# Sums of w1 moved between turned tiles, and ternary weights by rounding and clipping, in an eight-core feed-forward kernel

### What is the reference?

```python
gamma1 = mean(abs(W1)); Wq1 = clip(round(W1 / (gamma1 + 1e-5)), -1, 1)     # [2048, 512]
gamma2 = mean(abs(W2)); Wq2 = clip(round(W2 / (gamma2 + 1e-5)), -1, 1)     # [512, 2048]
x = x + memory_with_convolution(ctx, layernorm(x))      # x is [4, 2048, 512]
h = relu(layernorm(x) @ Wq1.T + b1)
x = x + h @ Wq2.T + b2
```

### What was edited?

Part 6 of w1 (counted from zero) is summed by ScalarE between the turned tiles 1 and 2 and no longer behind tile 3. Part 7 goes from ScalarE to VectorE, which sums parts 7 and 8 between tiles 1 and 2, with a plain reduction that takes absolute values and leaves no sizes. For chunks 6 to 15 of w1, GpSimd multiplies by half the inverse of w1's threshold and takes the minimum with 1, writing int16, which rounds; VectorE takes the maximum with -1 and halves it. So GpSimd waits for the inverse before chunk 6. VectorE makes the inverse in two small operations behind the first chunk. For w2, ScalarE multiplies by the inverse mean and writes int16 once for each chunk, and VectorE clips.

```diff
-DVE_PARTS = ((8,), (3, 4))
+DVE_PARTS = ((7, 8), (3, 4))
-SIDE_RING = 4
+W1_SIGNS = 6
-W1_LAST_SUMS = (6, 8, 7)
+W1_LAST_SUMS = (6, 7, 8)
 GpSimd:
                 for c in range(f, f + n):
-                    nc.gpsimd.tensor_scalar(w1_q[:, c, :], w1_raw[:, c, :], 0.0, SIGN_SIZE, ALU.is_ge,
-                                            ALU.subtract).then_inc(w1_signs_made, 1)
+                    if c < W1_SIGNS:
+                        nc.gpsimd.tensor_scalar(w1_q[:, c, :], w1_raw[:, c, :], 0.0, SIGN_SIZE, ALU.is_ge,
+                                                ALU.subtract).then_inc(w1_signs_made, 1)
+                        continue
+                    pool.wait_ge(inv_gamma_ready[0], 1)
+                    nc.gpsimd.tensor_scalar(w1_whole[:, c, :], w1_raw[:, c, :], inv_gamma[:, 0, 1:2], 1.0, ALU.mult,
+                                            ALU.min).then_inc(w1_signs_made, 1)
 ScalarE:
-                nc.scalar.activation(above[:, c % SIDE_RING, :], w2_raw[:, c, :], ACT.Sign, bias=thr[:, 1, 1:2])
-                nc.scalar.activation(w2_q[:, c, :], w2_raw[:, c, :], ACT.Sign, bias=thr[:, 1, 0:1]).then_inc(
-                    w2_sides_made, 1)
+                nc.scalar.activation(w2_whole[:, c, :], w2_raw[:, c, :], ACT.Copy,
+                                     scale=inv_gamma[:, 1, 0:1]).then_inc(w2_rounded, 1)
...
-            for t in range(T):
+            for t in range(T // 2):
                 first_parts(0, t, ph[t])
-            for j in range(6, len(W1_PARTS)):
-                if j not in DVE_PARTS[0]:
-                    abs_sum_w1(j)
+            abs_sum_w1(6)
+            for t in range(T // 2, T):
+                first_parts(0, t, ph[t])
 VectorE:
+            def invert_w1():
+
+                inverse = link(nc.vector.reciprocal(inv_gamma[:, 0, 0:1], po[0][:, 0:1]))
+                after(inverse)
+                nc.vector.tensor_scalar(inv_gamma[:, 0, 1:2], inv_gamma[:, 0, 0:1], SIGN_SIZE, None, ALU.mult).then_inc(
+                    inv_gamma_ready[0], 1)
...
-                nc.vector.scalar_tensor_tensor(w1_sizes[:, c * D:(c + 1) * D], w1_raw[:, c, :], -1.0, w1_raw[:, c, :],
-                                               ALU.mult, ALU.max, accum_out=wsum[:, 0, j:j + 1]).then_inc(
-                    dve_abs_summed[0], 1)
+                nc.vector.tensor_reduce(wsum[:, 0, j:j + 1], w1_raw[:, c, :], AX.X, ALU.add,
+                                        apply_absolute_value=True).then_inc(dve_abs_summed[0], 1)
...
                 dve.wait_ge(w1_signs_made, c + 1)
+                if c >= W1_SIGNS:
+                    return nc.vector.tensor_scalar(w1_q[:, c, :], w1_whole[:, c, :], -1.0, SIGN_SIZE, ALU.max, ALU.mult)
...
-                nc.vector.scalar_tensor_tensor(w2_q[:, c, :], above[:, c % SIDE_RING, :], 0.0, w2_q[:, c, :], ALU.max,
-                                               ALU.min).then_inc(w2_quant, 1)
+                nc.vector.tensor_scalar(w2_q[:, c, :], w2_whole[:, c, :], 1.0, -1.0, ALU.min, ALU.max).then_inc(
+                    w2_quant, 1)
...
-            for t in range(T):
+            for t in range(T // 2):
                 second_parts(0, t, ph[t])
             for j in DVE_PARTS[0]:
                 abs_sum_w1(j)
+            for t in range(T // 2, T):
+                second_parts(0, t, ph[t])
             dve.wait_ge(total_ready, 1)
             for first, end in W1_FIRST_CUTS:
                 quantise_w1(0, slice(first * P, end * P)).then_inc(w1_first_quant, 1)
+            invert_w1()
             for c in range(1, WQ_LEAD):
                 quantise_w1(c).then_inc(w1_quant, 1)
```

More of the change, by code:

```diff
@@ L12 @@
 BF16 = mybir.dt.bfloat16
+I16 = mybir.dt.int16
 NCORES = 8
@@ L64 @@
 CONV_TURN_AT = 11
-W2_SIDES_AFTER = (13, 15)
+W2_ROUND_AFTER = (13, 15)
 B2_SPREAD_AT = 12
@@ L141, in xattn_ffn_program @@
         w2_q = sb("w2_q", [P, CF, D], F16)
-        above = sb("above", [P, SIDE_RING, D], F16)
         conv_rows = sb("conv_rows", [P, D], F32)
@@ L160, in xattn_ffn_program @@
         w2_abs = sb("w2_abs", [P, 1], F32)
-        thr = sb("thr", [P, 2, 2], F32)
+        gamma = sb("gamma", [P, 1], F32)
+        inv_gamma = sb("inv_gamma", [P, 2, 2], F32)
         bn6 = sb("bn6", [P, 2, SLOTS, 6], F32)
@@ L188, in xattn_ffn_program @@
         w1_sizes = h_parts[:, :, :, :].rearrange("p c s g -> p (c s g)").bitcast(F32)
+        w1_whole = w1_q[:, :, :].bitcast(I16)
+        w2_whole = w2_q[:, :, :].bitcast(I16)
         warm = ident[:, :].bitcast(F16)
@@ L225, in xattn_ffn_program @@
         total_ready = sem("total_ready")
-        thr_ready = [sem("w1_thr_ready"), sem("w2_thr_ready")]
-        w2_sides_made = sem("w2_sides_made")
+        gamma_made = sem("gamma_made")
+        inv_gamma_ready = [sem("w1_inv_gamma_ready"), sem("w2_inv_gamma_ready")]
+        w2_rounded = sem("w2_rounded")
         w1_first_quant = sem("w1_first_quant")
@@ L379, in abs_sum_w2, with round_w2 @@
                                      ACT.Abs, accum_out=wsum[:, 1, j:j + 1]).then_inc(abs_summed[1], 1)
-            def side_w2(c):
+            def round_w2(c):
                 if c == 0:
-                    act.wait_ge(thr_ready[1], 2)
+                    act.wait_ge(inv_gamma_ready[1], 1)
                     for j in range(len(W2_PARTS)):
                         act.wait_ge(w2_loaded[j], DMA)
-                if c >= SIDE_RING:
-                    act.wait_ge(w2_quant, c + 1 - SIDE_RING)
-                nc.scalar.activation(above[:, c % SIDE_RING, :], w2_raw[:, c, :], ACT.Sign, bias=thr[:, 1, 1:2])
-                nc.scalar.activation(w2_q[:, c, :], w2_raw[:, c, :], ACT.Sign, bias=thr[:, 1, 0:1]).then_inc(
-                    w2_sides_made, 1)
+                nc.scalar.activation(w2_whole[:, c, :], w2_raw[:, c, :], ACT.Copy,
+                                     scale=inv_gamma[:, 1, 0:1]).then_inc(w2_rounded, 1)
             def first_parts(g, t, bank):
@@ L464, in _ @@
                                          ACT.Copy).then_inc(conv_t_ready, 1)
[L465 to L468, removed]
+                if c in W2_ROUND_AFTER:
+                    round_w2(W2_ROUND_AFTER.index(c))
+            for c in range(len(W2_ROUND_AFTER), CF):
+                round_w2(c)
                 if c == 5:
@@ L563, in second_parts, with invert_w2 @@
                                         xt_hi[:, :, t * P:(t + 1) * P], ALU.subtract).then_inc(xt_ready, 1)
[L565 to L573, removed]
+            def invert_w1():
[3 more added lines that the diff above has]
+                    inv_gamma_ready[0], 1)
+            def invert_w2():
+                dve.wait_ge(total_ready, 2)
+                nc.vector.tensor_scalar(gamma[:, 0:1], po[1][:, 0:1], 1.0 / (NF * D), EPS, ALU.mult, ALU.add).then_inc(
+                    gamma_made, 1)
+                dve.wait_ge(gamma_made, 1)
+                nc.vector.reciprocal(inv_gamma[:, 1, 0:1], gamma[:, 0:1]).then_inc(inv_gamma_ready[1], 1)
             def abs_sum_w1(j):
@@ L595, in quantise_w2 @@
             def quantise_w2(c):
-                dve.wait_ge(w2_sides_made, c + 1)
-                nc.vector.scalar_tensor_tensor(w2_q[:, c, :], above[:, c % SIDE_RING, :], 0.0, w2_q[:, c, :], ALU.max,
-                                               ALU.min).then_inc(w2_quant, 1)
+                dve.wait_ge(w2_rounded, c + 1)
+                nc.vector.tensor_scalar(w2_q[:, c, :], w2_whole[:, c, :], 1.0, -1.0, ALU.min, ALU.max).then_inc(
+                    w2_quant, 1)
             def hidden_first_rest(c):
@@ L650, in combine_w2 @@
                 t1, t2, t3, t4 = (w2_comb[:, j] for j in range(4))
-                dve.wait_ge(w2_sides_made, CF)
+                dve.wait_ge(w2_rounded, CF)
                 nc.vector.tensor_tensor(t3, right_of[1], right_of[0], ALU.subtract).then_inc(w2_comb_ready, 1)
@@ L749, in _ @@
                 elif c == 10:
-                    threshold(1)
-                    minus_threshold(1)
-            more_w2(len(W2_SIDES_AFTER))
+                    invert_w2()
+            more_w2(len(W2_ROUND_AFTER))
             def sum_conv():
```

### What does the profiler show before the change?

One profiled execution on the slowest core, in us unless ns is written; L12 is line 12 of the kernel. 1 busy time (PEld: TensorE's weight loads), 2 busy tenths in 40 slices (PEclk: granted clock), 3 DMA queues, 4 the chain that ended last, 5 costly groups with the idle time before them and its releaser, 6 DMA issues.

```text
span 147.4 us, 2124 instructions; the slowest of 8 cores (144.7 to 147.4 us)
## 1 busy us (share of the span) xinstructions
PE 129.3 (88%) x771; PEld 73.1 (50%) x771; DVE 117.8 (80%) x233; ACT 96.6 (65%) x169; POOL 48.7 (33%) x37
## 2 busy tenths in 40 slices
PE   1000998999999999999999999999999999799992
PEld 1000697444444543344444554444444478588891
DVE  0299897997899954989999949179999899935971
ACT  4007687289997599979993728679999777800000
POOL 5019999999990000000000003000000000299900
PEclk9999999999889999999999999999999999999999
DMA  3999999999999920000000000000000000000573
GB/s 109 240 321 303 321 340 340 342 343 335 323 328 349 336 120 0 0 0 0 0 0 4 0 0 2 0 4 0 0 0 0 0 4 0 0 0 25 193 249 106
DMA packets 5339, 18.58 MB, mean 126 GB/s; under 512 B 561, under 2 KB 1585, under 8 KB 4434
## 3 DMA queue, kind: packets, MB, share of 16 engines
q1 hardware_dynamic: 5330, 18.45, 38.2%
HBM read 16.35 MB, written 2.10 MB: 125 GB/s over the span
## 4 chain that ended last, share of the span: by engine, by line
PE 79%; DVE 12%; DMA 4%; ACT 2%; issue 1%; DVEq 0%
PE ph L903 36%; PE ph L916 10%; PE po L916 9%; PE ph L930 8%; PE ps L873 4%; DMA consts_chain<-chain_first_rows 4%; PE ps L930 2%; PE ps L1009 2%; DVE w_raw L643 2%; DVE bn L509 2%; PE ph L878 1%; PE po L860 1%; PE po L930 1%; PE ps L878 1%; DVE consts_chain L551 1%; DVE h_parts L610 1%
## 5 line engine op out<-in xcount | busy, mean ns | idle before, releaser
L903 PE MATMUL ph<-xt_hi,w_q 128*128 128x512 f16 x128 | 49.6, 387 | 0.1
L903 PE MATMUL ph<-xt_lo,w_q 128*128 128x512 f16 x128 | 49.6, 387 | 0.0
L340 POOL TENSOR_SCALAR w_q<-w_raw 128x512 f16<-128x512 f32 x16 | 33.7, 2133 | 7.9 <-DMA w_raw<-w 7.9
L903 PEld LDWEIGHTS ph<-xt_hi,w_q 128*128 128x128 f16 x128 | 12.7, 99 | 16.1 <-issue 3.1
L903 PEld LDWEIGHTS ph<-xt_lo,w_q 128*128 128x128 f16 x128 | 12.7, 99 | 15.3 <-issue 2.8
L873 PE MATMUL ps<-ident 128*128 128x256 f16 x49 | 8.7, 337 | 11.4 <-DVE consts_chain L551 11.4
L350 POOL TENSOR_TENSOR x_rest<-x_rest,b_all 128x512 f32<-128x512 f32 x4 | 5.9, 1516 | 37.1 <-ACT b_all L490 37.1
L916 PE MATMUL ph<-w_q,h_parts 128*128 128x512 f16 x64 | 16.4, 379 | 0.0
L916 PE MATMUL po<-w_q,h_parts 128*128 128x512 f16 x64 | 16.4, 379 | 0.0
L345 POOL TENSOR_TENSOR b_sum<-b_sum,conv_t 128x512 f32<-128x512 f32 x1 | 1.3, 1277 | 45.4 <-ACT conv_t L478 45.4
L603 DVE TENSOR_TENSOR h_parts<-h,h_parts 128x512 f16<-128x512 f32 x16 | 11.8, 738 | 5.2 <-ACT h L415 5.2
(11 more groups left out here) (119 smaller groups left out, 226.3 us busy)
## 6 DMA issues: line engine op xcount, KB each, us to landing
w_raw<-w SPq DMA_DIRECT2D x9, 512.0 KB, 12.8
w_raw<-conv_w SPq DMA_DIRECT2D x4, 1024.0 KB, 17.6
w_raw<-w SPq DMA_DIRECT2D x3, 1024.0 KB, 19.6
xs<-memory_rows SPq DMA_DIRECT2D x2, 512.0 KB, 19.5
x_rest<-x_rows SPq DMA_DIRECT2D x2, 512.0 KB, 21.7
out_rows<-consts_chain SPq DMA_DIRECT2D x4, 256.0 KB, 2.7
consts_chain<-chain_rest_rows SPq DMA_DIRECT2D x1, 768.0 KB, 7.4
out_rows<-x_rest SPq DMA_DIRECT2D x3, 256.0 KB, 2.9
```

Of the source, the lines that this page charges most:

```text
L340: nc.gpsimd.tensor_scalar(w1_q[:, c, :], w1_raw[:, c, :], 0.0, SIGN_SIZE, ALU.is_ge, ALU.subtract).then_inc(w1_signs_made, 1)
L903: last = nc.tensor.matmul(z_bank(g, c)[:, :], w1_q[:, c, k * P:(k + 1) * P], part[:, k, :], start=(k == 0 and part is xt_hi), stop=(k == C ...
```

### How long did it take before?

| | before |
|---|---|
| time, median of 3 | 149.1 us |
| the profiled execution, its own time | 149.28 us |
| its span, slowest core | 147.4 us |
| TensorE matmul busy | 129.3 us (88%) |
| VectorE busy | 117.8 us (80%) |
| ScalarE busy | 96.6 us (65%) |
| GpSimd busy | 48.7 us (33%) |
| w2's two comparisons on ScalarE | 11.4 us each, 16 chunks each |
| w2's join on VectorE | 10.6 us, 16 chunks of 678 ns |
| w1's joins on VectorE | 12.7 us, 18 operations |
| longest wait of TensorE after its first layer began | 1.1 us, once, for w2's sums of chunks |

### What happened to the run time?

Change in run time: -1.0%.

The kernel after takes 147.64 us (median of 5 runs), the kernel before 149.11 us beside it. The ratio is 0.990 with a 95% interval of 0.986 to 0.994: 1.5 us faster, 0.9 to 2.1 by the interval. I had forecast 0.5 us.

What follows compares the result with a forecast made beforehand. TensorE was taken to bound the kernel from 26.6 to about 115 us, so only its start counted: 0.7 us earlier, less 0.1 to 0.2 us for the inverse, gave -0.5 us, so 148.6 us (range 147.8 to 149.7).

Steps and rivals of the forecast that it cites:

- The order of the sums: Ahead of layer 1: sums between the tiles move VectorE's first piece from 26.09 to about 25.4 us, 0.7 us less.
- The inverse of the threshold: VectorE ahead of w1's chunk 1: two small operations, together about 0.4 us, for which 0.1 to 0.2 us was taken back.
- Faster work on VectorE behind TensorE's first product has nothing to shorten: From 26.6 to about 115 us the chain lies on TensorE almost unbroken, so faster ScalarE or VectorE work there gains nothing.
- w2's half of the change: Inside TensorE's stretch: dropping w2's second comparison (11.4 us of ScalarE) and its cheaper clip shorten nothing.
- GpSimd is off the path: w1's ten later chunks, held until about 26.8 us, end near 48 us; layer 1 wants the last at about 54 us.
- the feared 3 us: GpSimd's rounding taking 3 us, not 2.13: last chunk near 57 us, about 153 us in all; slower by over 2%: 0.04.

### Why the prediction fell short of the gain

**Main cause of the outcome.** The kernel gained twice, 1.5 us in all where I forecast 0.5. Ahead of layer 1, from the first normalised tile on VectorE to TensorE's first product, the stage went from 7.50 to 6.80 us (mean of eight cores), because the last sums of w1 moved between the turned tiles. In layer 1 TensorE no longer waits for VectorE at w2's sum, the small operation that adds up w2's partial sums: on cores at full clock, from the first product to the convolution it takes 28.40 us instead of 28.77 to 28.85. The sum is 1.1 us; the interval of the timing is 0.9 to 2.1 us.

**The order of the sums: right.** I had said that the first piece of w1 would come 0.7 us earlier, because VectorE's two sums move between the tiles and ScalarE's last sum no longer ends the wait for the total. On the cores where no load was late the stage fell from 7.16 to 6.48 us, 0.68 us, and VectorE no longer waits for the total (0.79 us before). With the order alone it fell to 6.51 us, and the kernel's ratio was 0.988 (0.982 to 0.994).

**The inverse of the threshold: a term that was not there.** I took back 0.1 to 0.2 us for the two small operations that make it on VectorE ahead of w1's chunk 1. They take about 0.3 us with their gaps (on the slowest core from 29.33 to the next operation at 29.60), but layer 1's first 96 products took 20.88 us on every core, with no wait for chunk 1. Before, the same stretch took 20.98 to 21.06 us on cores at full clock. The chunk has enough lead.

**"Faster work on VectorE behind TensorE's first product has nothing to shorten": the step that failed.** I read this from the chain of the slowest core alone, in which one stretch of TensorE of 22.60 us covers the first 96 products. That core's granted clock was 0.81 from 37 to 45 us, so TensorE came to w2's sum when it had long been made, and the wait that other cores have there was hidden. On the cores at full clock TensorE stood 0.1 to 0.2 us for w2's sum, which VectorE makes in order behind its joins of w1, and the pair of small products that followed the wait held the chain for 0.38 us instead of 0.12. The rounding shortens each of w1's ten later chunks on VectorE from about 0.75 to 0.29 us. Seven of these lie ahead of the sum. VectorE spends most of what it saves waiting for ScalarE, but on the cores compared it begins the sum 19.64 us behind TensorE's first product and no longer 20.78, 1.1 us ahead of its use. With only this clip changed back to a form of 0.72 us, VectorE began the sum after 20.80 us and layer 1 took 28.8 us again; the ratio to before was 0.996 (0.991 to 1.000), where the whole change has 0.986 (0.979 to 0.993) beside the same runs. A part of that rise is a late load and not this wait (below). With the rounding and the old order of sums, layer 1 took 28.40 us.

On the clip's speed the Trainium skill has a table, in "VectorE: DVE Perf Modes", section "The perf-mode tier table": it gives `tensor_scalar` four elements a cycle for bf16 data in SBUF and two for f32. This trace agrees in kind, with other 16-bit types: 286 ns for 512 elements from int16 to half precision, against 543 ns for a `tensor_scalar` of as many from f32 to f32 (the normalised rows of group 1).

**w2's half of the change: right that it is worth nothing.** ScalarE is 10.6 us less busy with the change. With w2 put back to two comparisons and the rest of the change kept, the ratio was 0.987 (0.979 to 0.994), no worse than the whole change.

**"GpSimd is off the path": nearly.** I forecast its end near 48 us, some 22 us behind TensorE's first product. It was 23.6 us behind it (24.3 to 47.9 us on one core); the chunk took 2.28 us, not 2.13, and the feared 3 us did not come. But I looked only at when layer 1 wants the last chunk. The convolution's last load may start only behind GpSimd, and in one execution of the whole change it came 0.5 and 0.3 us late on two of eight cores. Those were not the slowest, so it cost the kernel nothing there. In the execution with the slower clip, where GpSimd's ten chunks took 24.5 us, it came 0.2 to 0.4 us late on four cores, the slowest among them.

**What stays open.** The timed gain has its centre above the 1.1 us of the stages (ratios of 0.990 and 0.986). The time is that of the slowest of eight cores, and when a core's rows and w1 land varies by more than the gains: in the profiled execution of before, the first normalised tile began between 17.6 and 19.3 us. The mean span of the cores at full clock, which the slowest core does not decide, fell by 1.3 us (146.0 to 144.7 us, 13 and 4 executions). And in those executions 9 of 104 cores of before ran at a lower clock and none of 32 of after; in the profiled execution such a core took 1.2 us longer from its first product to the end (120.8 against 119.6 us). Whether the rest is this, the landing of loads or something real was not told apart.

### What carries over to other kernels?

Read the chain and the waits on several cores, and at full clock: a core whose TensorE runs slower hides the waits that set the others. An engine that is 80% busy beside a bottleneck may still be late at one point where it works in order, and cheaper work ahead of that point is then worth as much as the wait and what follows from it, no more (here 0.4 us, of 9.5 us saved on VectorE). Where a change holds an engine back, follow what its end releases, loads above all, and look up when they land.

### What did the runs show of the hardware?

- A join on VectorE with two inputs in SBUF took 0.75 us in most places and 1.10 us in some while GpSimd was at work; a `tensor_reduce`, with one input, took 0.67 to 0.68 us each time for 512 elements and 1.20 to 1.22 us each time for 1,024. The Trainium skill says in "SBUF — State Buffer", section "Who interferes with whom", that a VectorE instruction with two inputs in SBUF contends with a GpSimd instruction that reads it and that `tensor_reduce` never does on trn2. This trace agrees.
- GpSimd's time depends on VectorE's form too. Its ten rounded chunks took 22.65 us with VectorE's 0.29 us clip and 24.5 us with the 0.72 us form, the same on all eight cores of each run. Its ten chunks of signs, held until the first chunk of w1 was ternary, took 21.58 us.
- A delay of GpSimd that frees VectorE at one point loads it at another: that pause alone, in the kernel before, made layer 1 0.6 us longer (29.40 against 28.8 us).
- A load that was issued later landed later by less. The convolution's last megabyte was issued at 43.0 us on core 0 of the kernel before and landed after 10.9 us, at 53.9. On core 0 of the whole change, timed again, it was issued at 47.9 us and landed after 7.9 us, at 55.8: 4.9 us later at the start and 1.9 us at the end. In those 7.9 us the core moved about 1.8 MB (305 GB/s for 4 us, then 151), so other loads shared them. On the slowest core of after it was issued at 52.6 us and landed after 5.4 us. The page's row of GB/s for that core, in slices of 3.7 us:

```profile
GB/s 112 240 275 314 340 359 335 325 335 342 307 337 342 170 168 131 0 0 0 0 4 0 0 0 0 2 4 0 0 0 0 0 4 0 0 0 20 197 247 108
```

  The two slices near 170 are not a slow load but a pause and a fast one: the core moved 41 and 66 GB/s from 50 to 54 us, with little left to load until GpSimd was done, and 348 GB/s from 54 to 56 us.
